# A gated cross-attention and mixture-of-experts block: other PSUM banks for group 1's first feed-forward layer, 103 idle products in TensorE's waits, and a new order of work

## The chip, the cores and the metric

The kernel runs on one core of a Trainium2 chip. The metric is the device time of one execution in microseconds (us).

## The reference

Sixteen sequences of 128 tokens with 256 channels pass through four residual steps, each behind a layer norm. The reference, cut to its skeleton:

```python
x = x + tanh(g_xattn[0]) * wkv(w, u, k=layernorm(x), v=ctx)
x = x + tanh(g_ffn[0]) * (relu(layernorm(x) @ sign(up).T * up_scale) @ sign(down).T) * down_scale * output_scale
x = x + tanh(g_xattn[1]) * attention(layernorm(x), keys=[ctx, new], values=[ctx, new], wq, wk, wv, wo)
x = x + tanh(g_ffn[1]) * (expert_s(layernorm(x)) + sum over top 3 of 7 of weight_e * expert_e(layernorm(x)))
# wkv: a recurrence over the 128 tokens: p = decay * p + exp(k) * v, q = decay * q + exp(k), y = p / q with a bonus term
# expert: silu(x @ w1) * (x @ wg) @ w2, all 256 x 256
```

The first feed-forward layer has 1024 hidden channels.

## The kernel before

**The tiling.** The 16 sequences are taken in 8 groups of 2 (`G = 2`, `NG = 8`), so one group is 256 tokens and one [128, 512] tile holds its 256 channels. Each group passes through the same stages:

- `norm0`, `ramp`, `ktr`: first layer norm, a ramp that stands for the decay, and four 128x128 transposes on TensorE.
- `exp_a`, `exp_b` (ScalarE), `q_scan`, `p_scan` (VectorE scans), `den`, `den_inv` (a reciprocal in four pieces a group), `eav`, `ebv`, `num` (GpSimd), `y_raw`, `y_first`, `ytr` (transposes back), `x1`: the recurrence.
- `stat1`, `mv1`, `rstd1`, `shift1`, `norm1`, `ltr1`, `x1h`, `x1l`: second layer norm, transposed and split in a high and a low part.
- `up` (four a group), `relu`, `hid_hi`, `hid_lo`, `dn` (four a group), `ffn`, `x2`: the feed-forward layer. An `up` or a `dn` is 8 products of 256 columns, four with the high and four with the low part.
- `stat2` to `norm2`, `ltr2`, `x2h`, `x2l`, `qkv` (three of 12 products), `qc`, `kc`, `vc`, `score`, `max`, `expp`, `ptr`, `pt_copy`, `pv`, `att_copy`, `wo`, `x3`: attention. Group 0 does these by single sequences (`score0`, `ptr0`, `pv0`, `wo0`), the others by pairs.
- `stat3` to `norm3`, `ltr3`, `xmh`, `xml`, `logits`, `turn`, the router steps `r_...`, and for each of 8 experts `h1`, `tanh`, `act`, `h2`, `gated`, `ghi`, `glo`, `out`, `acc`. `h1`, `h2` and `out` are 12 products of 256 columns each.

Matrix products in full accuracy are three products of a high and a low part. The low parts of the weights (`att_lo`, `moe_lo`) are made on GpSimd, the last nine of `moe_lo` on VectorE.

**The order.** Every engine runs a loop over ticks. The table `AT` gives each piece of work a tick, and `due(op, tick)` returns the pieces of a stage that are due, so the table alone sets the order in each engine's queue. The engines run their queues in that order and meet only through semaphores. A later group's recurrence, feed-forward layer and attention are placed between the expert products of the group before it. Tick numbers carry no time.

**The banks.** PSUM has eight banks of 512 columns: `side0` to `side2`, two `h1`, two `h2`, and `expert_out`. Groups 2 to 7 put `up` in `side2` and `dn` in `side1`. Group 0 puts its four `up` in four different banks (`up_bank`, L250). Group 1 (`second = 1`) puts `up` in the two `h1` banks and `dn` in `h2` bank 0 (L253, L256). So group 1's `up` waits for group 0's attention to have left `h1` (L557 to L562), while the first `h1` waits for all of group 1's `relu` (L655) and the first `h2` for its `ffn` (L666). A `dn` of groups 2 to 7 waits for the attention's residual of the group before (L578), since `side1` serves both. Group 1's `ktr` and `ytr` use the `h2` banks, its `ltr1` uses `expert_out` (L241 to L248).

**Helpers.** L475 is the transpose of four blocks, L542 that of `ytr`, L481 every other product (`accumulate`). L689 is every plain copy of ScalarE, L694 its layer norms, L954 every low part made on VectorE, L1049 `den_inv`, L1039 and L1052 the scans. On GpSimd L864 and L868 are `rstd` and `shift`, L899 `att_lo`, L912 `eav`, L916 `ebv`.

## Time and profile before

| | |
|---|---|
| median of 3 runs | 495.48 us (495.0 to 497.12) |
| the profiled execution | 496.61 us |
| its span, first to last instruction | 494.2 us |
| mean granted TensorE clock | 0.989 |
| products (PE), busy | 3616, 451.0 us (91%) |
| VectorE, ScalarE, GpSimd busy | 331.1, 238.2, 222.2 us |

PE is the row of products, PEld that of weight loads, which run beside them. DVE is VectorE, ACT ScalarE, POOL GpSimd. An operation such as `h<-xh,up_sign` writes the tile on the left from those on the right; "128x256 f32 x4" is its shape and how many stand in a merged row. A merged row's time reaches from its first start to its last end, with the last product's way through the array, so neighbours overlap: what a product costs in a stream is the distance between starts. The brackets at the end of a row tell how long the engine had been idle and which instruction ended that.

### The profile page before, as it was taken

To read this page: it belongs to the slowest core of one execution; us is meant where nothing else is said; L and a number is where in the kernel's file an instruction comes from. 1 tells how busy PE (TensorE), PEld (TensorE's weight loads), DVE (VectorE), ACT (ScalarE), POOL (GpSimd) and SP (SyncE) were. 2 spreads that over 40 slices of the span, in tenths; PEclk is the share of its full clock that TensorE was granted. 3 is DMA by queue.
4 is the path that set the end of the run, shared out by engine and by line. 5 is a ranking of instruction groups with operands and counts; after the bars stand their busy time and mean duration, and the time that the engine had idled before them with its cause. 6 is when DMAs were issued, how large, how long until landed. Compare 5 with 4: busy or idle time off the path is not lost.

```text
span 494.2 us, 9848 instructions
## 1 busy us (share of the span) xinstructions
PE 451.0 (91%) x3616; PEld 439.6 (89%) x3616; DVE 331.1 (67%) x738; ACT 238.2 (48%) x494; POOL 222.2 (45%) x228
## 2 busy tenths in 40 slices
PE   0065977999999999999999999999999999999996
PEld 0064867999999999999999999999999999999996
DVE  3949679855489735986398736964598536645654
ACT  5466783544554463445554464545454453432321
POOL 1678847533463354633462454434462343122332
PEclk9998889999999999999999999999999999999999
DMA  5993200010001100020002000010000000000000
GB/s 146 352 344 98 85 1 0 23 48 19 23 0 34 54 1 24 1 66 20 23 2 65 24 0 23 25 43 1 23 1 21 23 2 23 1 1 0 23 1 21
DMA packets 26782, 20.83 MB, mean 42 GB/s; under 512 B 2928, under 2 KB 26736, under 8 KB 26736
## 3 DMA queue, kind: packets, MB, share of 16 engines
q1 hardware_dynamic: 26736, 20.21, 13.3%
q8 instruction: 29, 0.48, 0.4%
q14 instruction: 17, 0.14, 0.1%
HBM read 18.11 MB, written 2.10 MB: 41 GB/s over the span
## 4 chain that ended last, share of the span: by engine, by line
PE 88%; POOL 3%; SPq 2%; DVE 2%; issue 1%; DMA 1%; ACT 1%; DVEq 0%; ACTq 0%; POOLq 0%
PE h L481 39%; PE side L481 25%; PE expert_out L481 19%; PE side L475 3%; DMA att_lo_raw<-in_wvT_in 1%; POOL hid_lo L925 1%; POOL att_lo L899 1%; SPq L454 1%; PE side L507 1%; PE side L542 1%; POOL rstd_w L864 0%; SPq L451 0%; POOL rstd L864 0%; ACT xn L694 0%; DVE q_state L1049 0%
## 5 line engine op out<-in xcount | busy, mean ns | idle before, releaser
L928 POOL TENSOR_TENSOR gated_lo<-gated_lo_raw,gated_hi 128x512 fp32r<-128x512 f32 x64 | 86.3, 1348 | 128.7 <-ACT gated_hi L689 128.7
L481 PE MATMUL h<-xmh,moe_hi 128*128 128x256 f32 x512 | 84.8, 288 | 1.8 <-issue 1.8
L1192 DVE SCALAR_TENSOR_TENSOR x<-expert_out,wgt,x 128x256 f32<-128x256 f32 x112 | 49.0, 479 | 48.9 <-PE expert_out L481 48.1
L481 PE MATMUL h<-xml,moe_hi 128*128 128x256 f32 x512 | 81.4, 281 | 0.0
L481 PE MATMUL h<-xmh,moe_lo 128*128 128x256 f32 x512 | 81.3, 281 | 0.0
L689 ACT ACTIVATE gated_hi<-gated_lo_raw 128x512 fp32r<-128x512 f32 x66 | 41.6, 631 | 73.1 <-DVE gated_lo_raw L1177 72.1
L481 PEld LDWEIGHTS h<-xmh,moe_hi 128*128 128x128 f32 x512 | 69.5, 188 | 2.6 <-issue 2.2
L481 PEld LDWEIGHTS h<-xml,moe_hi 128*128 128x128 f32 x512 | 69.5, 189 | 0.0
L481 PEld LDWEIGHTS h<-xmh,moe_lo 128*128 128x128 f32 x512 | 69.4, 188 | 0.0
L1172 DVE SCALAR_TENSOR_TENSOR gated_lo_raw<-gated_lo_raw,h 128x512 f32<-128x512 f32 x64 | 43.6, 681 | 34.8 <-ACT gated_lo_raw L853 34.8
L853 ACT ACTIVATE gated_lo_raw<-h 128x512 f32<-128x512 f32 x64 | 38.1, 595 | 58.8 <-PE h L481 34.9
L1177 DVE TENSOR_TENSOR gated_lo_raw<-gated_lo_raw,h 128x512 f32<-128x512 f32 x64 | 43.8, 684 | 28.6 <-PE h L481 28.5
L925 POOL TENSOR_TENSOR hid_lo<-hid_lo_raw,hid_hi 128x512 fp32r<-128x512 f32 x28 | 37.4, 1339 | 39.4 <-ACT hid_hi L689 38.7
L864 POOL TENSOR_TENSOR rstd<-rstd,minus_half 128x2 f32<-128x2 f32 x24 | 18.2, 760 | 58.7 <-DVE rstd L951 58.5
L481 PE MATMUL expert_out<-moe_hi,gated_hi 128*128 128x256 f32 x256 | 42.6, 288 | 1.1 <-DVE x L1192 1.1
L481 PE MATMUL expert_out<-moe_lo,gated_hi 128*128 128x256 f32 x256 | 40.3, 279 | 0.0
L481 PE MATMUL expert_out<-moe_hi,gated_lo 128*128 128x256 f32 x256 | 40.2, 279 | 0.0
L481 PEld LDWEIGHTS expert_out<-moe_hi,gated_hi 128*128 128x128 f32 x256 | 34.9, 189 | 1.5 <-ACT gated_hi L689 1.2
L481 PEld LDWEIGHTS expert_out<-moe_lo,gated_hi 128*128 128x128 f32 x256 | 34.5, 188 | 0.0
L481 PEld LDWEIGHTS expert_out<-moe_hi,gated_lo 128*128 128x128 f32 x256 | 34.4, 188 | 0.0
L1049 DVE RECIPROCAL q_state<-q_state 128x128 f32<-128x128 f32 x32 | 29.3, 930 | 0.0
L792 ACT ACTIVATE hid_lo_raw<-side,up_col 128x256 f32<-128x256 f32 x48 | 20.0, 467 | 16.9 <-PE side L481 16.9
(211 smaller groups left out, 836.7 us busy)
## 6 DMA issues: line engine op xcount, KB each, us to landing
moe_lo_raw<-in_W SPq DMA_DIRECT2D x14, 256.0 KB, 6.4
xw<-in_x SPq DMA_DIRECT2D x8, 256.0 KB, 3.1
vT<-in_ctxT_in SPq DMA_DIRECT2D x16, 128.0 KB, 2.4
keys<-in_ctxT_in SPq DMA_DIRECT2D x16, 128.0 KB, 2.4
...
```

Of the source, the lines that this page charges most:

```text
L475: last = nc.tensor.transpose(dst[:, (c * G + b) * P:(c * G + b + 1) * P], src[:, b, c * P:(c + 1) * P], ident[:])
L481: last = nc.tensor.matmul(dst, a, b, start=(part == 0 and i == 0), stop=(part == parts - 1 and i == len(steps) - 1), skip_group_check=True)
L689: nc.scalar.activation(dst, src, ACT.Copy, scale=scale).then_inc(s[done], 1)
L792: last = nc.scalar.activation(hidden(n)[2][:, k * N:(k + 1) * N], up_bank(f, p)[:, k * N:(k + 1) * N], ACT.Relu, scale=up_col[:, 2 * p + k ...
L853: nc.scalar.activation(act_buf[:, n % 2], bank_h1[n % 2][:], ACT.Tanh, scale=-0.5).then_inc(s["tanhed"], 1)
L864: nc.gpsimd.tensor_tensor(rstd[i][:, 1], rstd[i][:, 0], minus_half[:], ALU.pow).then_inc(s[f"scaling{i}"], 1)
L925: nc.gpsimd.tensor_tensor(lo, raw, f32(hi), ALU.subtract).then_inc(s["hid_lo_done"], 1)
L928: nc.gpsimd.tensor_tensor(gated_lo[:, n % 2], act_buf[:, n % 2], f32(gated_hi[:, n % 2]), ALU.subtract).then_inc(s["glo_done"], 1)
L1049: nc.vector.reciprocal(part, part).then_inc(s["den_inv"], 1)
L1172: nc.vector.scalar_tensor_tensor(act_buf[:, n % 2], act_buf[:, n % 2], 1.0, bank_h1[n % 2][:], ALU.add, ALU.mult).then_inc(s["act_done"], 1)
L1177: nc.vector.tensor_tensor(act_buf[:, n % 2], act_buf[:, n % 2], bank_h2[n % 2][:], ALU.mult).then_inc(s["gated_done"], 1)
L1192: last = nc.vector.scalar_tensor_tensor(x23[g % 2][:, b], bank_out[:, b * D:(b + 1) * D], wgt[:, b, e - 1:e], x23[g % 2][:, b], ALU.mult, ...
```

## The change

**Banks and waits.** Group 1's `up` and `dn` go where those of groups 2 to 7 go, `side2` and `side1`. The waits that guarded the `h` banks go; those of the later groups take their place.

**Idle products.** A new stage `warm` puts 103 products into TensorE's queue whose result nobody reads. They write `expert_out`. The first 8 multiply the identity by itself (256 columns) and need only the identity. The other 95 are products of `up_sign` with itself, 512 columns each; the first of them waits for the first piece of `up_sign`. In the queue stand 8 ahead of `ktr` of group 0, 33 between it and `ytr` of group 0, 17 between that and `ltr1`, 5 ahead of `up`, 5 ahead of the third `dn`, 28 ahead of `ltr2`, 4 ahead of `ytr` of group 1 and `qkv`, and 3 ahead of `ptr0`.

**The order.** Every row of `AT` is new. Without the 103 ticks of `warm`, the last group's ticks are nearly those of before (`st_out` 1466 and 1552 become 1569 and 1655); the opening is put together anew. On TensorE the second group's `ktr` moves from ahead of group 0's `ltr1` to behind its last `up`; `ytr` of group 1 moves from behind `score0` to ahead of `qkv`; `ltr1` of group 1 and its first `up` move ahead of the second `wo0`; its other `up` and `dn` are placed around `ltr3` of group 0, the last two `dn` with the first `h1` and `h2` among them. On GpSimd `att_lo` moves from ahead of `rstd1` to behind two `moe_lo` that follow `ramp` of group 1, next to group 0's `hid_lo0` on VectorE, and `rstd1` of group 0 moves ahead of `rstd0` of group 1. On the SP queue `ld_v` of group 1 comes behind ten `ld_moe` instead of fourteen. On ScalarE `norm0` of group 1 moves from ahead of `norm1` of group 0 to behind its `x1h`. On VectorE `scales` and `stat0` of group 1 move behind `y_raw` and `y_first` of group 0, and group 1's four `den_inv` are placed one by one between `ffn`, `x2`, `stat2` and `mv2` of group 0; `p_scan`, `y_raw` and `y_first` of group 1 come ahead of `x2l`.

The diff, with the rows of `AT` cut to those spoken of, and each cut to its first values:

```diff
+WARM_SMALL = 8
...
 AT = {
...
-    "scales": (62,),
+    "scales": (121,),
...
-    "ld_v": (2, 80, 181, 336, 537, 724, 892, 1072),
+    "ld_v": (2, 111, 271, 469, 648, 827, 1007, 1186),
...
-    "att_lo": (68, 74, 81),
+    "att_lo": (183, 189, 193),
...
-    "stat0": (5, 71, 170, 258, 383, 563, 742, 920),
+    "stat0": (5, 76, 231, 293, 489, 666, 854, 1033),
...
-    "norm0": (17, 95, 233, 332, 534, 715, 885, 1076),
+    "norm0": (17, 156, 295, 462, 645, 830, 998, 1177),
...
-    "ktr": (26, 106, 254, 462, 640, 820, 1002, 1178),
+    "ktr": (34, 180, 388, 571, 745, 928, 1110, 1284),
...
-    "exp_a": (31, 113, 270, 465, 643, 824, 1009, 1182),
+    "exp_a": (39, 184, 392, 574, 749, 932, 1114, 1288),
...
-    "den_inv": (43, 52, 56, 59, 142, 145, 155, 158, 283, 292, 323, 324, 490, 497, 523, 528, 671, 700, 706, 709, 849,
+    "den_inv": (51, 60, 64, 67, 208, 213, 219, 223, 418, 438, 442, 445, 600, 603, 616, 622, 774, 778, 803, 809, 953,
...
-    "ytr": (79, 194, 363, 542, 727, 896, 1078, 1247),
+    "ytr": (110, 276, 470, 649, 833, 1009, 1188, 1359),
...
-    "ltr1": (109, 231, 398, 576, 757, 934, 1109, 1280),
+    "ltr1": (149, 321, 504, 678, 867, 1047, 1221, 1392),
...
-    "up": (116, 119, 122, 125, 247, 251, 259, 264, 411, 430, 435, 447, 596, 606, 615, 625, 780, 788, 800, 808, 946,
+    "up": (165, 168, 172, 176, 333, 343, 355, 364, 526, 533, 545, 553, 703, 715, 724, 740, 880, 889, 902, 911, 1065,
...
-    "dn": (129, 136, 141, 144, 269, 275, 297, 301, 427, 444, 452, 457, 611, 618, 631, 636, 797, 805, 813, 818, 964,
+    "dn": (182, 186, 201, 204, 351, 360, 373, 380, 542, 550, 558, 563, 718, 732, 738, 755, 898, 908, 916, 921, 1079,
...
-    "ltr2": (164, 333, 499, 680, 854, 1026, 1200, 1370),
+    "ltr2": (264, 417, 589, 784, 951, 1130, 1304, 1474),
...
+    "warm": (26, 27, 28, 29, 30, 31, 32, 33, 77, 78, 79, 80, 81, 82, 83, 84, 85, 86, 87, 88, 89, 90, 91, 92, 93, 94,
...
 }
 
-TICKS = 1 + max(max(t) for t in AT.values())
+TICKS = 1 + max(max(t) for t in AT.values() if t)
...
         def up_bank(f, p):
             if f == 0:
                 return (bank_h1[0], bank_h1[1], side[2], side[0])[p]
-            return bank_h1[p % 2] if f == second else side[2]
+            return side[2]
 
         def dn_bank(f):
-            return bank_h2[0] if f == second else side[1]
+            return side[1]
...
             for tick in range(TICKS):
+                for n in due("warm", tick):
+                    if n < WARM_SMALL:
+                        nc.tensor.matmul(bank_out[:, 0:2 * P], ident[:], ident[:].unsqueeze(1).to_broadcast([P, 2, P]), start=True,
+                                         stop=True, skip_group_check=True)
+                    else:
+                        if n == WARM_SMALL:
+                            pe.wait_ge(s["up_signed"], 1)
+                        nc.tensor.matmul(bank_out[:], up_sign[:, 0, 0:P], up_sign[:, :, 0:D], start=True, stop=True, skip_group_check=True)
...
                     if f == 0:
                         if p >= 2:
                             pe.wait_ge(s["x1l"], 1)
-                    elif f == second:
-                        relu_through(pe, n - 4 if p < 2 else n - 2)
-                        if p == 0:
-                            pe.wait_ge(s["att_copied"], G)
-                        if p == 1:
-                            pe.wait_ge(s["x3_ready"], G)
                     elif p > 0:
                         relu_through(pe, n - 1)
-                    elif f > second:
+                    else:
                         pe.wait_ge(s["x1l"], f + 1)
+                        pe.wait_ge(s["expp"], G * f)
...
-                    if p == 0 and f > second:
+                    if p == 0 and f > 0:
                         pe.wait_ge(s["x3_ready"], G * f)
...
                     if g == 0:
                         split_through(pe, 3 * e + 0)
-                        relu_through(pe, PAIRS * (second + 1) - 1)
...
                     if g == 0:
                         split_through(pe, 3 * e + 1)
-                        pe.wait_ge(s["ffn_scaled"], second + 1)
                         pe.wait_ge(s["x1_ready"], second + 1)
```

## Rows read from the trace of the kernel before

**Rows 1.** The page: busy tenths of TensorE in 40 equal slices.

```profile
PE   0065977999999999999999999999999999999996
```

**Rows 2.** Busy time by stretch; columns: length, PE, PEld, DVE, ACT, POOL, granted clock.

```profile
0.00:85.00 85.00, 46.31 (x281) 41.25 (x281) 60.79 (x129) 50.95 (x108) 55.56 (x72) 0.94 0.48 149
85.00:494.20 409.20, 404.73 (x3336) 398.40 (x3336) 270.29 (x611) 187.23 (x386) 166.61 (x156) 1.00 0.07 20
50.00:51.00 1.00, 1.00 (x7) 1.00 (x6) 1.00 (x1) 0.52 (x2) 1.00 (x2) 0.50 0.00 0
...
360.00:380.00 20.00, 20.00 (x163) 19.53 (x163) 19.42 (x46) 8.05 (x20) 10.57 (x9) 1.00 0.05 14
```

**Rows 3.** What TensorE waited for, whole span: us in total, times, longest.

```profile
PE side L542 <- DVE ea L1060: 12.0, 1, 12.0
PE side L475 <- DVE p_state L1034: 8.7, 1, 8.7
PE side L475 <- ACT xn L694: 7.7, 2, 4.6
PE h L475 <- POOL p_state L908: 5.1, 1, 5.1
```

**Rows 4.** TensorE in order of time, the opening: start, us, operation.

```profile
8.68 1.08 PE L475 MATMUL side<-ident,p_state 128*128 128x128 f32 x4 [8.68 <-DVE p_state L1034]
21.77 1.11 PE L542 MATMUL side<-ident,ea 128*128 128x128 f32 x4 [12.01 <-DVE ea L1060]
...
30.65 1.20 PE L481 MATMUL h<-xh,up_sign 128*128 128x256 f32 x4 [0.78 <-ACT xh L689]
...
36.31 0.63 PE L481 MATMUL side<-xl,up_sign 128*128 128x256 f32 x4
...
40.49 0.63 PE L481 MATMUL side<-down_sign,gated_lo 128*128 128x256 f32 x4
45.72 1.09 PE L475 MATMUL side<-ident,xn 128*128 128x128 f32 x4 [4.60 <-ACT xn L694]
47.54 1.19 PE L481 MATMUL side<-gated_hi,att_hi 128*128 128x256 f32 x4 [0.73 <-issue]
...
54.21 1.02 PE L481 MATMUL side<-keys,gated_hi_raw 128*128 128x256 f32 x4
...
55.93 0.60 PE L542 MATMUL h<-ident,ea 128*128 128x128 f32 x4
...
60.24 1.03 PE L481 MATMUL h<-wo,gated_lo_raw 128*128 128x256 f32 x4
...
82.05 0.73 PE L481 MATMUL h<-down_sign,hid_lo 128*128 128x256 f32 x4
```

**Rows 5.** VectorE in order of time, the opening.

```profile
11.69 1.23 DVE L1039 TENSOR_TENSOR_SCAN q_state<-decay,ea 128x512 f32<-128x512 f32 x1 [2.42 <-ACT ea L763]
...
14.80 2.27 DVE L1052 TENSOR_TENSOR_SCAN p_state<-decay,ea 128x512 f32<-128x512 f32 x1 [0.17 <-POOL ea L912]
...
20.46 0.74 DVE L938 BATCH_NORM_STATS2 stat_w<-xw 128x6 f32<-128x256 f32 x2
...
22.92 0.75 DVE L1066 SCALAR_TENSOR_TENSOR x<-side,gates,xw 128x512 f32<-128x512 f32 x1
...
35.31 1.41 DVE L954 TENSOR_TENSOR hid_lo<-hid_lo_raw,hid_hi 128x512 fp32r<-128x512 f32 x1
...
43.79 1.76 DVE L1049 RECIPROCAL q_state<-q_state 128x128 f32<-128x128 f32 x2
```

**Rows 6.** GpSimd in order of time, the opening.

```profile
14.73 1.25 POOL L916 TENSOR_TENSOR eb<-eb,vT 128x512 f32<-128x512 f32 x1
...
20.42 3.72 POOL L899 TENSOR_TENSOR att_lo<-att_lo_raw,att_hi 128x512 fp32r<-128x512 f32 x3 [1.94 <-ACT att_hi L689]
```

**Rows 7.** ScalarE in order of time, the opening.

```profile
26.87 1.08 ACT L694 ACTIVATE ea<-x,rstd 128x256 f32<-128x256 f32 x2
...
29.91 0.60 ACT L689 ACTIVATE xh<-side 128x512 fp32r<-128x512 f32 x1 [0.92 <-PE side L475]
```

More of the change, by code:

```diff
@@ L25 @@
[L25 to L30 removed]
+    "w_row": (10,),
+    "rstd0": (11, 130, 270, 319, 503, 676, 864, 1041),
     "chan0": (12,),
     "chan_exp": (13,),
[L33 to L37 removed]
@@ L56 @@
-    "exp_a": (31, 113, 270, 465, 643, 824, 1009, 1182),
-    "exp_b": (34, 117, 272, 470, 647, 827, 1014, 1187),
-    "q_scan": (35, 118, 274, 469, 645, 828, 1017, 1189),
-    "den": (39, 121, 280, 479, 654, 839, 1025, 1196),
-    "eav": (40, 138, 279, 475, 652, 833, 1027, 1195),
-    "p_scan": (46, 162, 287, 494, 674, 852, 1047, 1207),
-    "ebv": (44, 132, 284, 481, 658, 845, 1033, 1199),
-    "num": (53, 169, 300, 498, 678, 858, 1053, 1212),
-    "den_inv": (43, 52, 56, 59, 142, 145, 155, 158, 283, 292, 323, 324, 490, 497, 523, 528, 671, 700, 706, 709, 849,
-        871, 875, 879, 1030, 1032, 1055, 1058, 1203, 1222, 1228, 1232),
@@ L107 @@
-    "rowinv": (202, 373, 552, 726, 904, 1073, 1245, 1407),
[12 rows of a table removed]
-    "xmh": (245, 437, 617, 791, 975, 1149, 1320, 1455),
-    "xml": (249, 441, 619, 793, 977, 1150, 1323, 1457),
-    "hid_lo": (263, 268, 290, 294, 424, 438, 448, 454, 605, 614, 626, 633, 789, 801, 807, 815, 959, 973, 985, 991,
-        1137, 1146, 1161, 1168, 1308, 1324, 1331, 1339),
-    "logits": (256, 468, 646, 829, 1004, 1181, 1348, 1470),
-    "logits_out": (266, 473, 651, 834, 1011, 1185, 1352, 1474),
-    "turn": (271, 477, 655, 836, 1020, 1188, 1354, 1476),
@@ new lines @@
+    "q_scan": (43, 188, 411, 578, 753, 939, 1118, 1292),
+    "ld_keys": (44, 304, 450, 626, 820, 986, 1165, 1339),
+    "gates": (45,),
+    "ld_vals": (46, 328, 496, 670, 853, 1032, 1210, 1381),
+    "den": (47, 205, 415, 588, 761, 949, 1128, 1302),
+    "eav": (48, 202, 414, 585, 757, 945, 1124, 1298),
+    "ld_wo": (49,),
+    "ld_router": (50,),
+    "den_inv": (51, 60, 64, 67, 208, 213, 219, 223, 418, 438, 442, 445, 600, 603, 616, 622, 774, 778, 803, 809, 953,
+        956, 978, 981, 1132, 1135, 1157, 1160, 1306, 1309, 1331, 1334),
@@ new lines @@
+    "ebv": (52, 212, 421, 597, 766, 957, 1136, 1310),
+    "sign_dn": (53, 56, 58, 62),
+    "p_scan": (54, 226, 448, 631, 811, 984, 1163, 1337),
+    "ld_moe": (55, 57, 59, 63, 65, 66, 68, 69, 72, 73, 114, 115, 118, 120, 122, 124, 127, 129, 131, 151, 153, 155,
+        157, 159),
+    "num": (61, 232, 452, 633, 815, 988, 1167, 1341),
+    "y_raw": (70, 266, 458, 642, 823, 994, 1173, 1347),
+    "att_hi": (71, 74, 112),
+    "y_first": (75, 268, 467, 646, 825, 1004, 1183, 1355),
+    "ytr": (110, 276, 470, 649, 833, 1009, 1188, 1359),
[3 rows of a table added]
@@ new lines @@
+    "ptr0": (311, 315),
+    "moe_lo_b": (313, 332, 338, 349, 362, 371, 379, 390, 404),
+    "pt_copy0": (314, 320),
+    "rowinv": (317, 463, 635, 831, 1002, 1181, 1353, 1510),
+    "pv0": (318, 323),
+    "att_copy0": (322, 331),
+    "wo0": (326, 337),
+    "x30": (335, 341),
+    "stat3": (344, 509, 682, 876, 1046, 1220, 1391, 1527),
+    "hid_lo": (346, 356, 368, 375, 536, 546, 552, 560, 714, 727, 734, 748, 892, 903, 910, 918, 1073, 1083, 1089,
[6 rows of a table added]
+    "xmh": (363, 535, 704, 901, 1072, 1246, 1417, 1557),
```

173 lines of the change are left out of this document (88 added, 85 removed), and 87 rows, old and new, of the table AT.

## The prediction

> **What bounds the kernel now.** I read the page's slices first, then busy time by stretch, then what TensorE waited for, then the opening in order of time. In the slices TensorE stands at 9 from the seventh slice on with one exception, and low before it [rows 1]. By stretch: of the first 85 us it is busy 46.31, so 38.7 are idle; of the 409.20 after them 404.73 are busy with 3336 products, 0.121 us each [rows 2]. That second part is TensorE's own work, and no order makes it shorter. The opening is bound by something else, the single chain of group 0: recurrence, feed-forward layer, attention, each step on another engine. TensorE's longest waits name it: 12.0 us for VectorE's `y_first`, 8.7 for the first ramp, 7.7 for the normalised rows ahead of `ltr2` and `ltr3`, 5.1 for group 1's ramp [rows 3].
>
> The opening has a second loss. From 30.65 to 36.31 lie 28 products in 5.66 us, 0.202 each instead of 0.121, and from 47.54 to 54.21 the 36 of `qkv` in 6.67 us, 0.185 each [rows 4]. In between the granted clock is seen at 0.50, that is 1.2 of 2.4 GHz [rows 2], and each slow stretch follows idle time of TensorE. Transposes show it too: `ytr` took 1.11 after 12 us of idling and 0.60 for group 1, after other products [rows 4]. The two stretches lose 28 x 0.081 + 36 x 0.064 = 4.6 us. The estimate for the whole opening, with `ktr`, `ytr`, `ltr1`, `ltr2` at about 0.5 each and a third stretch of some 16 `up` products like the first, is 8 us. So what can be won at all is about 38.7 + 8 less what the chain needs.
>
> What counts is when TensorE has its dense work and how much is behind it. As the mark I take the end of group 1's last `dn`, 82.6 us before (start 82.05 and about 0.5) [rows 4]. Behind the mark then are also two 12-product expert stages and `ktr`, `logits`, `turn` of 1.8 us together, which the new order puts after it; so the comparable time of before is 80.8.
>
> **Step 1, `ytr` and `x1` of group 0.** `scales` (about 0.4) and `stat0` of group 1 (0.74 [rows 5], 0.7 of it counts) no longer stand ahead of `y_raw` and `y_first`, and `att_lo`, which held GpSimd from 20.42 for 3.72 us [rows 6] beside `y_first`, is gone from there (0.4). `ytr` comes at 20.2 instead of 21.77 and at the full clock takes 0.5 less: `x1` at 20.9 instead of 22.92.
>
> **Step 2, up to `x1h`.** `rstd1` no longer waits behind `rstd0` of group 1, nor `norm1` behind the like operation `norm0` of 1.08 us [rows 7]: I take 0.9. `ktr` of group 1 no longer stands ahead of `ltr1`; normalised at 27.95, `x1h` began at 29.91 [rows 7], 1.96 later, and needs about 0.5. `x1h` at 25.5, a gain of 4.4. The five idle products behind `ltr1` overrun it by about 0.5, so `up` starts at 26.6 instead of 30.65.
>
> **Step 3, the idle products.** Nothing of before has 512 columns; bounds are one product of 256 (0.121) and two of 256 at the low clock (0.404). I take two at the full clock, 0.24, since twice the columns is twice the stream: 33 take 7.9, or with the first ten at the low clock 9.6, in a wait that is now 10.4 (9.8 to 20.2); 17 take 4.1 in 4.0; 28 take 6.7 in 8.1; 5, 4 and 3 take 1.2, 1.0 and 0.7. The first 8 end ahead of the ramp at 8.68. Cost beyond the overrun: nothing, hidden by the waits; if the waits shrink, they are late. The return is the 8 us of slow clock, counted in each step. Behind the one wait they add, `up_signed`, stands `ytr`, which is not due before 20.2. On the SP queue `ld_v` of group 1, with its wait for `y_ready`, comes four weight loads earlier; it was issued well after that event and stays so, at no cost to the loads behind it.
>
> **Step 4, the feed-forward layer of group 0.** Four `up` at the full clock take 4 x 8 x 0.121 = 3.9, against 6.1: end 30.5; then `ktr` of group 1, 0.6, formerly hidden, now in the path. ScalarE's `exp_a` of group 1 and VectorE's `q_scan` (1.23 undisturbed [rows 5]) stand ahead of the last two high and low parts. Without other hindrance the last `dn` ends at 35.6, against 41.1 [rows 4].
>
> **Step 5, a hindrance.** `p_scan` took 2.27 where `q_scan`, same shape, took 1.23, and it began at 14.80 under GpSimd's `ebv`, 14.73 to 15.98 [rows 5, 6]. Group 0's first `hid_lo` took 1.41 [rows 5] with GpSimd at `eav`; the others, with GpSimd idle, about 0.7. The new order runs three `att_lo` (1.24 each [rows 6]) beside them. Five VectorE operations of the chain can each meet one: between 0 and 5 x 1.24 = 6.2 us. I take 1.5, two meetings of 0.7. The last `dn` ends at 37.1.
> The Trainium skill, page SBUF — State Buffer, section on the two separate sides, has the rule: GpSimd and a VectorE operation with two SBUF inputs exclude one another for the whole instruction. The trace agrees with it, 2.27 against 1.23. By the rule alone, with every meeting full, this step would cost its upper bound, and the time would be that of the first rival.
>
> **Step 6, to `qkv`.** Before, 4.6 us lay between the last `dn` and `ltr2` [rows 4]. Now four `den_inv` are placed one by one among `ffn`, `x2`, `stat2` and `mv2`; two took 1.76 [rows 5], so four add 3.5: `ltr2` at 45.2, against 45.72. `ytr` of group 1 stands ahead of `qkv` and needs `p_scan`, `num`, `y_raw` after `mv2`: 47.8, just later than `qkv` began before (47.54). At the full clock `qkv` takes 36 x 0.121 = 4.4 and ends at 52.2, against 54.21.
>
> **Step 7, attention of group 0 and the layer of group 1.** Before, 7.1 us from the end of `qkv` to that of `wo0` (60.24 + 1.03) [rows 4]. Added are three idle products (0.7), one `up` (1.0) and two norms of 1.08 on ScalarE between its softmax steps, of which I count one: 9.9, end 62.1. No gain is left there, but group 1's recurrence, `ltr1` and first `up` are done. The rest of its layer fills the wait for `ltr3`. With `side2` as the only bank each `up` waits for the `relu` before it (0.84 and the way there), filled by `wo0`, `dn`, `ltr3`, `h1`: `hid_lo` on GpSimd (1.3 each) sets the pace, four of them and the layer norm between, so 11.3 us to the last `dn`: 73.4. Before that took 21.3. Two expert stages are done by then.
>
> **The sum.** 80.8 - 73.4 = 7.4. Of TensorE's waits behind the mark (1.9 us from 85 on, 0.8 of them at once) I take 0.8 as gone, and 0.3 for the rest of slow clock: 8.5. The dense part stays as it is, since later groups keep their banks and waits. The profiled execution (496.61, span 494.2, 2.4 around it) gives 488.1; it is 1.1 above the median of 495.48, so the median comes to 487.0.
>
> **The rivals.**
> - The chain is held up more: step 5 in full (4.7 more) and no second gain. For it: GpSimd is busy in all of that stretch. Against: before, most meetings cost half. 8.5 - 4.7 = 3.8, or 491.7. Chance 0.17.
> - The waits are no longer than the idle products that fill them: after `ktr` 95 x 0.24 = 23, and 4 more in small waits, 27 in place of 30 idle and 8 slow, 11 gained, and no hindrance: steps 5 and 6 are cheap, since TensorE's filling shows where waits were expected. 484.0. Chance 0.17. It needs VectorE free in the fourth to seventh microsecond behind `dn`.
> - Nothing: the chain of group 0 is no shorter at `xmh`, and the work of group 1 that now fills its waits is missed later behind other waits: within 2.5 us of 495.5. About 0.5%, 2.5 us, is what a measurement of this kernel can tell from no change. Chance 0.08.
> - Slower: the dense part opens. From 360 to 380 VectorE is busy 19.42 of 20 while TensorE has no gap [rows 2]; each of six groups has such a stretch. If the new positions put `acc`, `act` and `x1` behind scans and reciprocals there, TensorE waits. Decides from 1.9 us a group on, 11.3 in all; at 2.5 a group, 15 lost, 502. Against: the late ticks are those of before but for the 103. Chance 0.06.
> - The forecast: 0.52.
>
> **How the numbers follow.** Over 0.5% faster (below 493.0): forecast, both smaller and larger gain, 0.86 less 0.03 for their edges: 0.83. Within: 0.08 + 0.02 = 0.10; slower 0.07. The range takes the first two rivals with a margin of 2 us below the one and 1.3 above the other: 482.0 to 493.0.
>
> **What would show it.** TensorE's granted clock at 1.00 through `qkv` and the `up` of both groups, 36 products of `qkv` in 4.4 us. `x1` near 20.9, `x1h` near 25.5, last `dn` of group 0 at 36 to 38, `qkv` from 47 to 49, last `dn` of group 1 near 73, and from there hardly a wait. Steps are wrong if slow-clock stretches remain, if `hid_lo` are all above 1.4 (step 5), if `ltr2` comes before 43 (step 6), if TensorE shows waits of over 2 us behind 90 us. The whole is wrong if TensorE's idle time with the idle products is no less than 38.

## The result, and the profile after

The changed kernel takes 495.3 us (median of 20 runs, 493.63 to 496.67), the kernel before 496.06 beside it (20 runs): ratio 0.9984, with a 95% interval from 0.9976 to 0.9992. That is no change by the prediction's own bound of 0.5%, where 487.0 with a range from 482 to 493 had been forecast. The profiled execution spans 494.6 us; before it was 494.2.

The page after, section 2, TensorE's busy tenths and granted clock in 40 slices:

```profile
PE   8698789999999999999999999999999999999996
PEclk9898999999999999999999999999999999999999
```

Busy time by stretch (columns as in [rows 2]):

```profile
0.00:85.00 85.00, 71.90 (x407) 61.09 (x408) 59.99 (x121) 50.50 (x105) 53.81 (x70) 0.94 0.48 149
85.00:494.60 409.60, 404.17 (x3322) 396.98 (x3321) 273.25 (x617) 186.70 (x389) 168.58 (x158) 1.00 0.07 20
```

In the first 85 us TensorE is now busy 71.90 instead of 46.31 [rows 2], 25.6 more: the opening looks full. The mean clock there is 0.94 as before. Behind 85 us it is busy 404.17 in 409.60, against 404.73 in 409.20. A busy share is no measure here, since 103 products compute nothing.

What TensorE waited for after, whole span (us in total, times, longest):

```profile
PE side L558 <- DVE ea L1069: 4.0, 1, 4.0
PE side L483 <- ACT xn L703: 3.2, 5, 1.6
```

The 12.0 for `y_first` [rows 3] have become 4.0. That is the first surprise: by the prediction's own sums 33 idle products were to fill that wait (10.4) with 0.8 to 2.5 left over (9.6 or 7.9 of products). TensorE after in order of time:

```profile
8.95 7.78 PE L545 MATMUL expert_out<-up_sign 128*128 128x512 f32 x33
20.71 1.12 PE L558 MATMUL side<-ident,ea 128*128 128x128 f32 x4 [3.99 <-DVE ea L1069]
21.48 6.63 PE L545 MATMUL expert_out<-up_sign 128*128 128x512 f32 x17
27.95 0.60 PE L483 MATMUL side<-ident,ea 128*128 128x128 f32 x4
...
29.54 0.63 PE L489 MATMUL h<-xh,up_sign 128*128 128x256 f32 x4
...
40.62 1.22 PE L489 MATMUL side<-down_sign,gated_lo 128*128 128x256 f32 x4 [0.49 <-DVE gated_lo L963]
41.63 7.62 PE L545 MATMUL expert_out<-up_sign 128*128 128x512 f32 x28
50.84 0.84 PE L483 MATMUL side<-ident,xn 128*128 128x128 f32 x4 [1.59 <-ACT xn L703]
...
53.75 0.72 PE L489 MATMUL side<-gated_hi,att_hi 128*128 128x256 f32 x4
...
66.94 1.03 PE L489 MATMUL h<-wo,gated_lo_raw 128*128 128x256 f32 x4
...
72.84 0.93 PE L483 MATMUL side<-ident,xn 128*128 128x128 f32 x4 [0.87 <-ACT xn L703]
...
79.88 0.65 PE L489 MATMUL side<-down_sign,hid_lo 128*128 128x256 f32 x4
```

The 33 idle products start at 8.95 and take 7.78, 0.236 each; they are over at 16.73, 4 us ahead of `ytr`. Windows after (columns as above) show the clock:

```profile
16.00:20.00 4.00, 0.72 (x4) 0.26 (x2) 3.90 (x5) 2.63 (x5) 1.37 (x2) 1.00 1.11 353
20.00:22.00 2.00, 1.29 (x5) 1.25 (x6) 1.42 (x5) 1.23 (x3) 0.00 (x0) 0.50 1.14 337
...
24.00:26.00 2.00, 2.00 (x6) 1.52 (x6) 0.69 (x6) 0.95 (x2) 1.72 (x4) 0.50 1.11 349
26.00:28.00 2.00, 2.00 (x9) 1.54 (x8) 0.00 (x0) 0.76 (x2) 0.00 (x0) 0.79 1.10 349
```

TensorE idles almost from 16.7 to 20.7, and at 20 the granted clock stands at 0.50 (1.2 GHz). So `ytr` takes 1.12 as before, and the 17 idle products ahead of `ltr1` 6.63, 0.39 each. ScalarE shows that they now hold up the chain (after, in order of time):

```profile
25.05 1.09 ACT L703 ACTIVATE ea<-x,rstd 128x256 f32<-128x256 f32 x2 [3.82 <-POOL rstd L877]
...
28.58 0.60 ACT L698 ACTIVATE xh<-side 128x512 fp32r<-128x512 f32 x1 [1.83 <-PE side L483]
```

`norm1` is done at 26.1, `ltr1` starts at 27.95, when the last idle product lets it: about 1.8 us late. The filler that was costed at nothing stands on the path.

VectorE after, the layer of group 0, and GpSimd beside it:

```profile
32.62 2.39 DVE L963 TENSOR_TENSOR hid_lo<-hid_lo_raw,hid_hi 128x512 fp32r<-128x512 f32 x2
...
35.72 1.52 DVE L1048 TENSOR_TENSOR_SCAN q_state<-decay,ea 128x512 f32<-128x512 f32 x1
37.17 3.39 DVE L963 TENSOR_TENSOR gated_lo<-gated_lo_raw,gated_hi 128x512 fp32r<-128x512 f32 x2
```

```profile
31.49 2.98 POOL L912 TENSOR_TENSOR moe_lo<-moe_lo_raw,moe_hi 128x512 fp32r<-128x512 f32 x2
34.42 5.59 POOL L908 TENSOR_TENSOR att_lo<-att_lo_raw,att_hi 128x512 fp32r<-128x512 f32 x3
```

The four low parts take 5.78 us, where one took 0.7 with GpSimd idle and 1.41 beside `eav` [rows 5]. GpSimd's three `att_lo` take 5.59, where they took 3.72 [rows 6]. Both engines lose, as if two such instructions that meet ran one behind the other; a single such meeting is shown further down, at the end of the experiments.

Where the chain stands (us; "repaired" is c1, one of the experiments below; the marks come from one profiled execution of each kernel):

| mark | before | forecast | after | repaired |
|---|---|---|---|---|
| `x1` of group 0 | 22.92 | 20.9 | 21.87 | 20.93 |
| first `up` | 30.65 | 26.6 | 29.54 | 26.78 |
| last `dn` of group 0, end | 41.1 | 37.1 | 41.84 | 37.26 |
| `ltr2` | 45.72 | 45.2 | 50.84 | 45.69 |
| `qkv` | 47.54 | 47.8 | 53.75 | 48.98 |
| `wo0`, end | 61.3 | 62.1 | 67.97 | 62.02 |
| last `dn` of group 1, end | 82.8 (81.0 comparable) | 73.4 | 80.53 | 75.12 |
| median | 495.48 | 487.0 | 495.3 | 489.68 |

The last row of before reads 82.05 and 0.73, so the mark is 82.8 where the prediction took 82.6. The profiled execution of after (496.47) is 1.2 above its median, so its marks are rather late than early. Of the 7.4 us forecast ahead of the mark about 0.5 came, 81.0 less 80.53. At group 3's `qkv` the same products are done in both kernels: after reaches it at 204.67, before at 206.60, 1.93 ahead; the 0.76 us of waiting that before had at 84.97 is gone, as forecast. What was ahead is lost behind that: at group 7's `qkv` it is 423.09 against 422.66, 0.43 behind. A row that comes three times (252.9, 308.34 and 363.77) names the place of most of it:

```profile
252.90 0.84 PE L483 MATMUL side<-ident,xn 128*128 128x128 f32 x4 [0.23 <-ACT xn L703]
```

This is `ltr2` of groups 4, 5 and 6; before it took 0.60, 0.60 and 0.69, with no wait. For group 4 it stood 12 products further back. For groups 5 and 6 its place is the same, ahead of `out`, and `norm2` is what comes late. `rstd2` of group 5 on GpSimd, before and after:

```profile
304.93 0.69 POOL L864 TENSOR_TENSOR rstd<-rstd,minus_half 128x2 f32<-128x2 f32 x1 [0.40 <-DVE rstd L951]
```

```profile
305.13 1.53 POOL L873 TENSOR_TENSOR rstd<-rstd,minus_half 128x2 f32<-128x2 f32 x1 [2.38 <-DVE rstd L960]
```

After, the next group's `q_scan` stands right behind `mv2` on VectorE and runs from 304.96 to 306.18, beside it; before it came at 306.39. `shift2` takes 0.75 instead of 0.20 as well. In group 6 `rstd2` took 1.53 before too, and `ltr2` had next to no slack.

### The profile page after: what moved, and what is told of

It is laid out like the page before. It is cut to its first block, busy times and chain, and to the rows that moved or that the text cites. A ratio compares the mean times of both kernels' runs of the same rounds, so it can differ in the third digit from the quotient of the medians.

```text
span 494.6 us, 10060 instructions
## 1 busy us (share of the span) xinstructions
PE 476.1 (96%) x3727; PEld 458.1 (93%) x3727; DVE 333.2 (67%) x738; ACT 237.2 (48%) x494; POOL 222.4 (45%) x228
## 4 chain that ended last, share of the span: by engine, by line
PE 80%; DVE 10%; issue 4%; POOL 3%; DMA 1%; ACT 1%; SPq 0%; DVEq 0%; ACTq 0%; POOLq 0%
PE h L489 33%; PE side L489 22%; PE expert_out L489 19%; PE side L483 2%; PE expert_out L545 2%; POOL rstd L873 1%; DVE q_state L1058 1%; DVE x L1107 1%; PE side L558 1%; DMA xw<-in_x 1%; PE side L515 1%; DVE p_state L1061 1%; DMA vT<-in_ctxT_in 1%; DVE x L1103 1%; ACT xn L703 1%
## 5 line engine op out<-in xcount | busy, mean ns | idle before, releaser
L937 POOL TENSOR_TENSOR gated_lo<-gated_lo_raw,gated_hi 128x512 fp32r<-128x512 f32 x64 | 83.7, 1307 | 128.2 <-ACT gated_hi L698 127.5
L934 POOL TENSOR_TENSOR hid_lo<-hid_lo_raw,hid_hi 128x512 fp32r<-128x512 f32 x28 | 36.4, 1300 | 37.4 <-ACT hid_hi L698 36.9
L873 POOL TENSOR_TENSOR rstd<-rstd,minus_half 128x2 f32<-128x2 f32 x24 | 20.4, 849 | 47.2 <-DVE rstd L960 47.1
L801 ACT ACTIVATE hid_lo_raw<-side,up_col 128x256 f32<-128x256 f32 x56 | 23.4, 468 | 25.2 <-PE side L489 25.1
```

Source lines behind the costliest of these rows:

```text
L801: last = nc.scalar.activation(hidden(n)[2][:, k * N:(k + 1) * N], up_bank(f, p)[:, k * N:(k + 1) * N], ACT.Relu, scale=up_col[:, 2 * p + k ...
L873: nc.gpsimd.tensor_tensor(rstd[i][:, 1], rstd[i][:, 0], minus_half[:], ALU.pow).then_inc(s[f"scaling{i}"], 1)
L934: nc.gpsimd.tensor_tensor(lo, raw, f32(hi), ALU.subtract).then_inc(s["hid_lo_done"], 1)
L937: nc.gpsimd.tensor_tensor(gated_lo[:, n % 2], act_buf[:, n % 2], f32(gated_hi[:, n % 2]), ALU.subtract).then_inc(s["glo_done"], 1)
```

## The experiments

Orders are cut to the steps that move, a step with its group or its number. All ratios are to the kernel before, run beside them (its medians 496.0 to 496.7), with 95% intervals. Medians of runs at different times differ by up to 0.7 for the same kernel, so the ratios compare.

### Idle products: none, and 47 instead of 33

```diff
 TensorE, e1
-  all 103 idle products
 TensorE, e2
-  33 idle products
+  47 idle products
   ytr 0
```

> The changed kernel without its 103 idle products, all else the same. Theory A (they give the clock back in the up and qkv products, and their overrun ahead of ltr1 takes a part of that away): ltr1 of group 0 starts about 1.9 us earlier (26.1 instead of 27.95), but the 32 up products then take about 2.3 us more and the 36 of qkv 2.3 more, so the last dn of group 1 ends about 3 us later than 80.4 and the time is about 498, 3 us above the changed kernel. Theory B (what they give and what they take are equal, the missing gain lies here): the time is within 1 us of the changed kernel.

> The changed kernel with 47 instead of 33 idle products between ktr and ytr of group 0, so that they end near 20.0 instead of 16.7 and TensorE is not idle for 4 us ahead of ytr. Theory A (the clock fell because of that idle time, and so the 17 products behind ytr held up ltr1): the granted clock stays at 1.00 from 20 to 27 us, the 17 take 4.1 instead of 6.6 us, ltr1 starts near 26.1 instead of 27.95, and the last dn of group 1 and the whole time come 2 us earlier (about 493.3). Theory B (a later wait takes it up: VectorE's work for group 1 sets the start of qkv): ltr1 is 1.9 us earlier, qkv less than 1 us, and the time moves by less than 1 us.

Without: 494.61, ratio 0.997 (0.996 to 0.998). With 47: 493.79, 0.9957 (0.9945 to 0.9969). The counts as made are worth nothing or a little less: 0.7 us better without them, with intervals (after has 0.9976 to 0.9992) that still touch. With 14 more the clock is 1.00 in the whole profile, the 17 products behind `ytr` end in time, and `ltr1` comes 4.5 us behind `ytr` instead of 7.2; the time is 1.3 better than after.

### `att_lo` away from the low parts; `den_inv` behind the layer norm

```diff
 GpSimd, e3
+  att_lo 0, att_lo 1
   rstd1 of group 0
   ...
   shift0 of group 1
+  att_lo 2
   ...
-  att_lo 0, att_lo 1, att_lo 2
 VectorE, e4
-  den_inv of group 1 (four, between ffn, x2, stat2)
   mv2 of group 0
+  den_inv of group 1 (four)
```

> The changed kernel with the three att_lo of GpSimd moved from beside the hid_lo of group 0 to where GpSimd is idle (two ahead of rstd1 of group 0, one behind shift0 of group 1). Theory A (GpSimd and VectorE block each other there): the four hid_lo, 2.39 + 3.39 us in the changed kernel, come to under 4 us, the last dn of group 0 ends near 39.5 instead of 41.7, and the time falls by 2 us (493.3). Theory B (the lengthening has another cause, or later waits take it up): the hid_lo stay above 5 us, or the dn come earlier and the time moves by less than 1 us.

> The changed kernel with the four den_inv of group 1 moved from between ffn, x2, stat2 and mv2 of group 0 to behind mv2. Theory A (two things hold up qkv, and ytr of group 1, which stands ahead of it in TensorE's queue, is the later one): ltr2 starts about 3.5 us earlier (47.3 instead of 50.84), ytr of group 1 and qkv stay within 0.7 us of 53.3 and 53.75, and the time within 1 us. Theory B (the four den_inv alone hold up qkv): qkv starts 3 us earlier and the time falls by 2 to 3 us (about 492.5).

`att_lo` early: 493.48, 0.9945 (0.9927 to 0.9963). `q_scan` fell from 1.52 to 1.21 and the second pair of low parts from 3.39 to 2.36; the first pair stayed at 2.41, since `moe_lo` still runs beside it. That is 1.9 us for three instructions of GpSimd. The new place has a price of its own: in the profiled execution (494.85, the slowest of six) `y_first` met the first `att_lo` and took 1.14 instead of 0.17.

`den_inv` later: 495.59, 0.9988 (0.9974 to 1.0002), no gain, and `ltr2` at 50.34 where the theories had 3.5 us sooner for `ltr2` or 3 us for `qkv`. VectorE did finish `mv2` at 45.2 instead of 48.1. GpSimd in order of time, in this run, shows who took that over:

```profile
43.33 4.25 POOL L912 TENSOR_TENSOR moe_lo<-moe_lo_raw,moe_hi 128x512 fp32r<-128x512 f32 x3
47.55 0.69 POOL L873 TENSOR_TENSOR rstd<-rstd,minus_half 128x2 f32<-128x2 f32 x1
48.22 0.21 POOL L905 TENSOR_TENSOR gate_lo<-gate_raw,gate_hi 128x16 fp32r<-128x16 f32 x1
48.40 1.16 POOL L877 TENSOR_TENSOR rstd<-mv,rstd 128x4 f32<-128x4 f32 x1
```

`rstd2` has its input at 45.2 and stands behind three `moe_lo` until 47.55; `shift2` takes 1.16, 0.20 elsewhere, beside `p_scan` on VectorE. So the layer norm of group 0 had two bounds of nearly equal length, VectorE and GpSimd's queue, and the forecast costed only the first.

### The banks alone, and the idle products alone, in the old order

```diff
 b1: kernel before, up and dn of group 1 in the banks of the later groups
   dn 4
+  up 7
 b2: kernel before, TensorE
+  8 small, ktr 0; 50, ytr 0; 21, ktr 1; 4, up 0; 17, ltr2 0; 2, qkv 0; 11, ltr3 0
```

> The kernel before with the change of banks and waits alone, and its order but for up of group 1's last pair, which goes behind its first dn (with one bank for all four it could not stand ahead of it). Theory A (the one bank costs in the old order, where the four up of group 1 stand close together): the up of group 1 wait for the relu ahead of them, the last dn of group 1 ends 2 us later than 82.8 and the time is about 497.5. Theory B (the banks are free in either order): within 1 us of the kernel before.

> The kernel before, its banks and its order, with 113 idle products in TensorE's waits: 8 ahead of ktr of group 0, 50 ahead of ytr, 21 ahead of ktr of group 1, 4 ahead of up, 17 ahead of ltr2, 2 ahead of qkv, 11 ahead of ltr3 (the last 11 write an h2 bank). Theory A (the clock is worth in full what the slow stretches lose, if no idle product overruns): granted clock 1.00 throughout, up of group 0 take 4 instead of 6.2 us, qkv 4.4 instead of 6.7, and the time falls by 5 to 7 us (about 489.5). Theory B (as in the changed kernel without idle products, what TensorE wins is waited for elsewhere): the time falls by less than 2 us.

Banks alone: 497.05, 1.0006 (0.9996 to 1.0017). 113 idle products alone: 496.48, 1.0 (0.9987 to 1.0014). Neither moves anything. The second was a riddle: `qkv` ran at the full clock and `wo0` ended at 58.53, 2.7 us sooner, yet `ltr3` came at 67.73, 2.2 us later than before. Two things did it. The first shows on GpSimd in this run:

```profile
49.39 10.10 POOL L920 TENSOR_TENSOR moe_lo<-moe_lo_raw,moe_hi 128x512 fp32r<-128x512 f32 x7
59.45 0.70 POOL L881 TENSOR_TENSOR rstd_w<-rstd_w,minus_half 128x2 f32<-128x2 f32 x1
60.12 0.68 POOL L881 TENSOR_TENSOR rstd<-rstd,minus_half 128x2 f32<-128x2 f32 x1
```

`rstd1` of group 1 waits behind seven `moe_lo` until 60.12, `norm1` of group 1 behind it, and `norm3` of group 0 behind that on ScalarE, at 64.64; before it began at 64.88. Of the 2.7 us that TensorE had won by `wo0`, 0.24 was left. The prediction's single chain of group 0 was thus not the only one in the old order. The second thing is the last 11 idle products; TensorE in this run:

```profile
62.32 1.18 PE L484 MATMUL expert_out<-ident,ea 128*128 128x128 f32 x4 [3.79 <-ACT ea L711]
63.15 4.75 PE L546 MATMUL h<-up_sign 128*128 128x512 f32 x11
67.73 0.60 PE L484 MATMUL side<-ident,xn 128*128 128x128 f32 x4
```

`ltr1` of group 1 came late too, TensorE had idled 3.79 us, and the 11 products took 0.43 each at a granted clock of 0.50. `norm3` was done at 65.72, and `ltr3` began when they let it, at 67.73; before it had begun 0.65 behind the start of `norm3`, here 3.09. So the lateness of `ltr3` is theirs, 2.4 us of it. This is the overrun of step 3 again.

### GpSimd's queue, with and without idle products

```diff
 GpSimd, b3 and g2: b2's kernel; d1 and g1: the kernel before
+  rstd0 of group 2, rstd1 of group 1, shift0, shift1
   moe_lo 13, 14
-  rstd0 of group 2, rstd1 of group 1, shift0, shift1
```

> The old order with the 113 idle products, and on GpSimd rstd0 of group 2, rstd1 of group 1 and their two shifts two moe_lo earlier (ahead of moe_lo 13 instead of behind moe_lo 14). Theory A (in the old order GpSimd's queue of moe_lo holds up norm1 of group 1, and behind it on ScalarE norm3 of group 0, so that no faster TensorE could help): norm1 of group 1 starts near 58.5 instead of 61.7, ltr3 near 64.5 instead of 67.7, the last dn of group 1 ends 3 us earlier and the time is 493.4, 3 us below the same kernel without this move. Theory B (VectorE's own work sets the pace): less than 1 us.

> The kernel before with its order and without idle products; only rstd and shift of group 1's first norm and of group 0's second norm go ahead of the last three moe_lo on GpSimd, as in the run with 113 idle products that came to 493.6. Theory A: both are needed; without idle products TensorE's slow clock keeps group 0's own chain as late as before (wo0 ends near 61.3), so the move alone gives at most 1: 495.4 (495 to 496). Theory B: the clock gave nothing there, GpSimd's queue was the whole bound, and the move alone gives the same 2.5 to 3: 493.6.

> The old order with the move of rstd and shift on GpSimd alone, now beside the same kernel with 113 idle products. Theory A (idle products are worth something once the queue is mended): 1.5 to 3 slower than that one, 495.5. Theory B (they are not; the profiled spans, 492.6 and 492.2, are the truth and the two medians came from different times): within 0.8 of it.

> The old order with the same move and 113 idle products. Theory A: 493.6 again, 1.5 to 3 faster than without idle products. Theory B: within 0.8 of it.

| old order | no idle products | 113 idle products |
|---|---|---|
| GpSimd as before | 1 | 1.0 (0.9987 to 1.0014) |
| `rstd1` ahead | 0.9997 (0.9987 to 1.0008), 0.9994 (0.9983 to 1.0006) | 0.9947 (0.9928 to 0.9967), 0.9942 (0.9923 to 0.996) |

Each change alone is worth nothing and both together 2.6 to 2.9 us. With the slow clock the queue is not yet missed: in g1 `rstd1`, moved ahead, still waited 1.74 us for VectorE and came at 58.88, hardly sooner than the 59.27 of before. With the full clock it is missed: `norm3` begins at 63.90 in b3 and 63.50 in g2, 0.7 and 1.1 sooner than in b2. But `ltr3` comes 3.2 and 3.6 sooner, for the wait ahead of `ltr1` shrinks from 3.79 to 0.64 and the 11 idle products behind it run at the full clock and end in time. TensorE in b3:

```profile
60.88 2.76 PE L546 MATMUL h<-up_sign 128*128 128x512 f32 x11
64.55 0.93 PE L484 MATMUL side<-ident,xn 128*128 128x128 f32 x4 [0.90 <-ACT xn L711]
```

So the table shows that there were two bounds of nearly equal length, but its 2.6 to 2.9 are not the price of the queue alone: in these profiles the larger part is the overrun that the queue caused. No run has the idle products without those 11, so the shares of the time are not shown. The first pair (b3, d1) ran on different chips, the second (g1, g2) side by side, and both say the same. The move passes the last two `moe_lo`; the expectation of d1 speaks of three.

### `ltr2` of groups 4 to 6; `stat0` of group 3

```diff
 TensorE, e5: groups 4, 5, 6
-  ltr2
   out 24 (32, 40)
+  ltr2
 VectorE, e7
-  stat0, mv0 of group 3
   max of group 0, both halves
+  stat0, mv0 of group 3
```

> The changed kernel with ltr2 of groups 4, 5 and 6 placed behind the out that follows it. Theory A (the new order puts ltr2 of these groups 0.23 us ahead of its norm, and each time 0.65 us of TensorE's dense stretch is lost, which nothing gives back): the three waits are gone and the time falls by 1.9 us (about 493.4). Theory B (the small waits only move to qkv or to the acc of the next expert): within 0.7 us.

> The changed kernel with stat0 and mv0 of group 3 behind both max of group 0's attention. In the changed kernel stat0 waited 2.24 us for the load of x and both held up max from 59.0 to 60.76. Theory A (that wait lies on the path): ptr0 starts 1.5 us earlier, the last dn of group 1 ends 1.5 us earlier and the time falls by 1.5 us (about 493.8). Theory B (norm1 of group 1, which stands ahead of pt_copy on ScalarE, sets the pace there): less than 0.7 us.

`ltr2` behind the next 12 products: 493.28, 0.994 (0.9927 to 0.9953), 2.2 us for three waits of 0.23. From the `qkv` of group 3 to that of group 6 it takes 0.6 less for each group (51.1, 54.8 and 54.8 us, against 51.7, 55.4 and 55.4). That is 1.9 of the 2.2. A stop costs more than the idle time in its row: the four transposes behind it take 0.84 instead of 0.60 too, 0.47 of the 0.6 together. `stat0` later: 495.68, 0.9992 (0.998 to 1.0004): the wait for `x` of group 3 ahead of `max` goes, and the time does not follow.

### All three repairs, and group 0 first

```diff
 c1 = e2 + e3 + e5
 c2 = c1, but idle products 8, 47, 17, 3, 2, 17, 4, and
   TensorE
-  ytr of group 1
   qkv, both score of group 0
+  ytr of group 1
   both ptr, first pv of group 0
-  ltr1 of group 1
   second pv, first wo0
-  up 4
   second wo0
+  ltr1 of group 1, up 4
   up 5
   (moves on the other engines as in the expectation)
```

> The changed kernel with three repairs together: 47 instead of 33 idle products ahead of ytr, the three att_lo out of the way of hid_lo, ltr2 of groups 4 to 6 behind the next out. Theory A (three separate losses of 1.5, 1.8 and 1.9 us, which add up): the time is 490.1, 5.2 us below the changed kernel. Theory B (the first two reach the same chain and the later one of VectorE takes one of them up): 491.5 to 492.5.

> The three repairs, and group 1's recurrence taken out of the way of group 0's attention: its den_inv behind mv2, its ytr, x1, stat1 and mv1 behind the scores and max, its norm1, ltr1 and first up behind the last wo0, x2l ahead of its y_raw, stat0 of group 3 behind xml, rstd3 of group 0 ahead of three moe_lo; 98 idle products. Theory A (what ate my forecast gain is group 1's recurrence placed ahead of qkv and of the softmax): qkv starts near 45 instead of 53.75, the last wo0 ends near 58 instead of 68, ltr3 near 63, the last dn of group 1 near 73, and the time is about 486. Theory B (GpSimd and VectorE have no room for it: what is put off for group 1 comes back ahead of its up): the last dn of group 1 stays at 77 or later and the time at 490 or above.

The three repairs: 489.68, 0.9867 (0.9849 to 0.9885), with g3 below the fastest kernel of this study. The single gains over after are 1.3, 1.9 and 2.2, 5.4 in all; together they give 5.8. They add up within the noise, so they were three separate losses. TensorE in this run:

```profile
8.63 10.95 PE L546 MATMUL expert_out<-up_sign 128*128 128x512 f32 x47
20.24 0.66 PE L559 MATMUL side<-ident,ea 128*128 128x128 f32 x4 [0.65 <-DVE ea L1070]
20.65 4.15 PE L546 MATMUL expert_out<-up_sign 128*128 128x512 f32 x17
24.85 0.93 PE L484 MATMUL side<-ident,ea 128*128 128x128 f32 x4
...
45.69 1.09 PE L484 MATMUL side<-ident,xn 128*128 128x128 f32 x4 [2.06 <-ACT xn L704]
46.42 2.06 PE L546 MATMUL expert_out<-up_sign 128*128 128x512 f32 x4
```

Even here one wait is not filled well: 2.06 us behind the 28 idle products, and the granted clock is 0.50 from 46 to 48, so that the next four idle products take 0.5 each.

Group 0 first: 495.01, 0.9972 (0.9958 to 0.9986). `qkv` came at 47.03 and `wo0` ended at 59.5, 2.5 us sooner than in c1, but one `up` of group 1 then waited 4.1 us for `x1l`, behind `mv3` on VectorE, and the last `dn` of group 1 ended at 80.74. What was won for group 0 was taken from group 1, as the theory that expected no gain had it.

### Taking single parts out of the repaired order

```diff
 d2: c1 without idle products
 d3: c1, group 1's layer in its old banks
   TensorE
-  h2 0
   dn 7
+  h2 0
   VectorE
-  gated 0
   x2 of group 1
+  gated 0
 d4: c1
   VectorE
+  x2l of group 0
   y_raw, y_first of group 1
-  x2l of group 0
   TensorE
-  ytr of group 1
   qkv 0
+  ytr of group 1
 g3: c1 with the move of e7
```

> The order with the three repairs (489.7), without any idle product. Theory A: where the idle products end before the chain is ready they are worth the slow clock they prevent; qkv runs at half clock again, last dn of group 1 near 76.5 instead of 75.1, and the time is 491.3. Theory B: they give back no more than from the unchanged order (494.6 without, 493.8 with 47): 490.4 or less.

> The order with the three repairs, but group 1's feed-forward layer in its old banks (h1's two banks in turn for up, h2's first for dn), so that h2 of the first expert stage goes behind the last dn of group 1, and gated, ghi and glo of it behind x2 of group 1. Theory A: the banks are worth only that h2 and what hangs on it: the last dn of group 1 comes no later than 75.1, the expert stage 12 products later, and the time stays within 0.8 of 489.7. Theory B: the single bank of up sets the pace of the layer (four up, each behind the relu before it), two banks in turn end it 1.5 us sooner, and the time is 488.2. Theory C: h2 of the first stage is missed on TensorE: over 490.8.

> The order with the three repairs; x2l of group 0 goes ahead of y_raw of group 1 on VectorE, and ytr of group 1 behind the first 12 products of qkv. Theory A: ytr of group 1 held qkv back (ltr2 45.7, qkv 49.0); qkv now starts at 47.2, wo0 ends 1.5 us sooner and the time is 488.4. Theory B: what lies behind qkv (ltr1 of group 1, norm3) is no earlier, so the time stays at 489.7 within 0.5.

> The order with the three repairs, and stat0 and mv0 of group 3, which wait for its x from memory (0.93 us), behind both max of group 0 on VectorE. Theory A: the maximum, and with it the softmax of group 0, comes 1 us sooner, 489.2. Theory B: norm1 of group 1 on ScalarE and the layer of group 1 set the pace there, no gain: 490.0 within 0.6.

Without idle products: 491.41, 0.9899 (0.9883 to 0.9916); they are worth 0.0032 of 496.7, 1.6 us, once their counts fit better. Its first `up` rows take 1.05 again, and the last `dn` of group 0 ends at 39.71, 2.45 later than in c1; 0.6 of that was there at the first `up`.

Old banks: 492.05, 0.9918 (0.9899 to 0.9937), 2.5 us worse. The new banks, with the places of `h2` and `gated` that they allow, are worth that much here; in the old order they were worth nothing. TensorE in this run:

```profile
64.69 0.71 PE L490 MATMUL h<-xh,up_sign 128*128 128x256 f32 x4 [1.61 <-DVE x L989]
...
72.00 0.72 PE L490 MATMUL h<-xmh,moe_hi 128*128 128x256 f32 x4 [1.20 <-issue]
...
76.39 0.72 PE L490 MATMUL h<-xmh,moe_hi 128*128 128x256 f32 x4 [0.83 <-issue]
```

The second `up` of group 1 waits until VectorE has read `wo0`'s second half, which its old bank demands, and the first expert stages find `h1`'s banks taken by the layer: 3.6 us of waits that c1 does not have. Its one wait of that kind is 1.24 for `hid_lo`.

`qkv` ahead of `ytr`: 492.23, 0.9909 (0.9886 to 0.9932), 2.1 us worse. The profiled execution is the slowest of six (489.66 to 493.57), and its `ktr` is 0.8 later than c1's. `qkv` began at 48.86, against 48.98, and after its first 12 products TensorE waited for `y_first`. `x1` of group 1 came at 52.54 instead of 49.37. VectorE in this run:

```profile
50.51 1.28 DVE L1070 COPY ea<-vT 128x4 f32<-128x4 f32 x1
...
56.88 0.75 DVE L948 BATCH_NORM_STATS2 stat_w<-xw 128x6 f32<-128x256 f32 x2 [2.31 <-DMA xw<-in_x]
...
59.12 0.41 DVE L975 TENSOR_REDUCE row_max<-side 128x1 f32<-128x256 f32 x1
```

The load of group 3's `x` takes the buffer that `x1` of group 1 frees; it is issued at 53.32 instead of 50.15, `stat0` of group 3 waits for it, and `max` of group 0 stands behind that, at 59.12 instead of 54.54. A step of group 1 moved back 3 us thus came back to group 0 through a load.

`stat0` later in the repaired order: 489.28, 0.9866 (0.9843 to 0.9888), the same ratio as c1: no gain there either. Four of its five executions took 489.05 to 489.39; the profiled one took 492.08 (span 490.3, c1's 487.3) and shows how thin the fit of the idle products is. TensorE and VectorE:

```profile
8.89 10.95 PE L546 MATMUL expert_out<-up_sign 128*128 128x512 f32 x47
22.18 1.11 PE L559 MATMUL side<-ident,ea 128*128 128x128 f32 x4 [2.34 <-DVE ea L1070]
22.95 5.21 PE L546 MATMUL expert_out<-up_sign 128*128 128x512 f32 x17
```

```profile
20.90 1.22 DVE L1070 COPY ea<-vT 128x4 f32<-128x4 f32 x1
```

The first scan began 0.9 later than in c1's execution, and `y_first`, a copy of 4 columns at 20.90, met an `att_lo` that began at 20.83, and took 1.22, where c1's took 0.17. So `ytr` came 1.9 later, the wait was 2.34 instead of 0.65, the clock was 0.50 from 22 to 25, and the first `up` was 2.8 late.

## Why the prediction was wrong

**The steps that failed.** The median is 8.3 us above the forecast (495.3 against 487.0). Three terms account for 5.8 of it (c1): step 3 costed the idle products at nothing beyond a small overrun, where their count let the clock fall and held `ltr1` up (1.3 by e2); step 5 took 1.5 for a hindrance that cost 3.3 (1.9 by e3); and the sum left the dense part as it is, where three stops of `ltr2` cost 0.6 each (2.2 by e5). About 2.5 are left (1.9 by the ratio to the 495.48 that the prediction starts from). c1's rows place most of it between the end of `wo0` and the last `dn` of group 1, 13.1 us for 11.3; its cause stays open.

**What bounds it.** One premise was wrong too: the chain of group 0 was called single. In the old order GpSimd's queue (`rstd1` behind `moe_lo`) was nearly as long: in b2 2.7 us won by `wo0` left 0.24 at `norm3`. After the change the same happens to `rstd2` (e4). Time taken from one of two nearly equal bounds returns little. What `rstd1` behind `moe_lo` costs in the changed order no run shows.

**Steps 1 and 2** (`x1`, `x1h`). `x1` at 21.87 against 20.9; in executions with the clock kept it was 20.93 (c1). `x1h` at 28.58 against 25.5: 1.0 of the 3.1 came in with `x1`, 1.8 was the overrun of step 3, and norms and queues went as worked out (`norm1` done at 26.1, 4.3 behind `x1`).

**Step 3** (idle products). The price of one was right: 0.24 forecast, 0.236 measured. The sum failed in two ways. The ten products at the low clock did not come, so 33 took 7.8 and not 9.6; and the wait was not 10.4, from 9.8, but 11.8, from 8.95, since `ktr` began at 8.32 and took 0.66. The forecast gave the remainder no cost, and it was 4.0 us, after which the clock was at 0.50 and the next 17 cost 0.39 each. "Hidden by the waits" held only where they ended close to the end of the wait. The 8 us of clock to come back were over-read: with counts that fit better the idle products bring 1.6 (d2), and 2.6 in the old order with GpSimd's queue mended (g1, g2). Why so much less is not shown by a run.

**Steps 4 and 5** (layer of group 0, hindrance). From the first `up` to the last `dn` 9.0 were forecast without hindrance and 10.5 with it; 12.3 came. So the hindrance cost 3.3, over twice the 1.5 taken and about half of the upper bound of 6.2: a term mis-sized. The rows show `q_scan` 0.3 over its 1.23 and the low parts 3.0 over four times 0.7. Moving `att_lo` alone returned 1.9 (e3), and in c1 the stretch takes 10.5. The Trainium skill, page SBUF — State Buffer, section on the two separate sides, says of a VectorE instruction with two SBUF inputs and a GpSimd instruction that reads SBUF that whichever starts first holds the shared ports to its end. The trace agrees with that rule: 3.39 for two instructions of 0.7, and on the other engine 5.59 for three of 1.24. Not every meeting came in full: 3.3 against the 6.2 of the upper bound. The first rival had this in full and put the whole at 491.7, with 0.17.

**Step 6** (to `qkv`). Forecast 8.1 from `dn` to `ltr2`, measured 9.0; in c1 8.4. Four `den_inv` do lie on VectorE's path, but taking them off moved `ltr2` by 0.5 at most, for GpSimd is next (e4). Placing `ytr` ahead of `qkv` was right, and dearer to undo than the forecast's 2.6 us suggested (d4).

**Step 7** (attention of group 0, layer of group 1). The best step: 14.2 from `qkv` to the end of `wo0` measured, 14.3 forecast; 12.6 from there to the last `dn`, 11.3 forecast. The four `hid_lo` took 1.26 to 1.51 as said, but that they set the pace shows only in part: TensorE waited for one of them in c1, 1.24 us, and for none in the profile of after.

**The sum.** "The dense part stays as it is" failed: three `ltr2` met waits that cost 0.6 each, and e5 returned 2.2. The mark of before was read 0.2 early, which changes nothing. The slow rival had looked at VectorE's busy stretches for it; the wait was for ScalarE's `norm2`. It came late for groups 4 to 6 as `rstd2` on GpSimd, 1.53 beside a scan instead of 0.69 (group 5), and `shift2` behind it were lengthened: the hindrance of step 5 once more, in a part that was taken as unchanged.

**Which case came.** By its number the rival "nothing" (0.08), by its mechanism only in part. Group 0 was not merely no shorter but 7.3 us later at `ltr3`, and three separate losses ate most of the gain. That the time came out within 0.2% of before is luck of the sum: 1.9 us ahead at group 3's `qkv`, and about as much lost again by three stops behind it. c1 takes them out: 0.9867 of 495.48 is 488.9, 1.9 above the forecast and within its range, and its marks in the table lie within 0.5 of the forecast up to `ltr2`, within 1.8 behind. So the mechanism of the change was real, and the forecast was one of a kernel with counts and places that this one does not have.
